# Order of VectorE's work within a group: maximum and new maximum ahead of the accumulation and the second run of counts

### Which function is being tuned?

```python
def _rgat_layer(h, src, dst, edge_type, W, q, k, b):
    n = h.shape[0]
    xw = jnp.einsum('nf,rfg->rng', h, W)
    out_j = xw[edge_type, src]
    out_i = xw[edge_type, dst]
    logits = jax.nn.leaky_relu((out_i @ q + out_j @ k)[:, 0], NEG_SLOPE)
    alpha = _segment_softmax(logits, dst, n)      # exp(logits - max), divided by the sum, per destination
    agg = jax.ops.segment_sum(alpha[:, None] * out_j, dst, num_segments=n)
    return agg + b
```

### What was edited?

In each group DVE's order was: accumulation of the group two back, first run of counts, one-hots (all but the last), maximum, second run of counts (where there is one), new maximum, last one-hot. It becomes: first run of counts, one-hots, maximum, new maximum, accumulation of the group two back, second run of counts, last one-hot. No instruction and no wait is added or removed. A run is in `run_counts` (L991), the accumulation L949, the maximum L961 and L964, the new maximum L973.

```diff
@@ -1017,8 +1017,6 @@
                     for k in range(TURN):
                         g = i * TURN + k
                         lagging = not first or k >= 2
-                        if lagging:
-                            accumulate(g - 2, (k - 2) % TURN, b[k])
                         turn_of = i if k >= 2 else i - 1
                         counts_now = not whole or i >= COUNT_FROM[l]
                         counts_then = lagging and (not whole or turn_of >= COUNT_FROM[l])
@@ -1029,9 +1027,11 @@
                         for j in new[:-1]:
                             tile_one_hots(i, j)
                         maximum(g, k)
+                        new_maximum(g, k)
+                        if lagging:
+                            accumulate(g - 2, (k - 2) % TURN, b[k])
                         for j in ready[1:]:
                             run_counts(turn_of, j)
-                        new_maximum(g, k)
                         for j in new[-1:]:
                             tile_one_hots(i, j)
                         if whole:
```

### Where does the old version spend its time?

The page is one execution under the profiler, slowest core; times in us unless marked ns, Lnnn a source line. Parts: engine busy times, 40 slices in busy tenths (PEclk is TensorE's granted clock), DMA queues, the critical chain, the costliest instruction groups (busy, mean ns, idle before and its releaser), DMA issues.

```text
span 2826.3 us, 69993 instructions
## 1 busy us (share of the span) xinstructions
PE 2142.6 (76%) x13109; PEld 1669.1 (59%) x13110; DVE 1843.0 (65%) x8359; ACT 1259.2 (45%) x3766; POOL 1669.2 (59%) x1823
## 2 busy tenths in 40 slices
PE   5667777777777777786777677777777778999996
PEld 3466566665666666645666566666656655565554
DVE  6677777777777777758777777777777775010102
ACT  3445555555555555534555555555555554010001
POOL 3567777777777777737777777777777770000000
PEclk9779999999998998999999999999999999999998
DMA  5723444444444444464444444444444447747571
GB/s 198 220 69 100 119 117 118 115 118 116 116 119 115 116 117 113 121 225 115 116 116 118 116 118 119 117 115 114 119 115 117 118 117 333 293 196 316 235 311 58
DMA packets 269614, 411.58 MB, mean 146 GB/s; under 512 B 51788, under 2 KB 225670, under 8 KB 266488
## 3 DMA queue, kind: packets, MB, share of 16 engines
q1 hardware_dynamic: 209554, 291.70, 28.8%
q0 software_dynamic: 55440, 116.19, 17.6%
q10 hardware_dynamic: 4566, 3.04, 0.4%
HBM read 252.58 MB, written 158.16 MB: 145 GB/s over the span
## 4 chain that ended last, share of the span: by engine, by line
PE 30%; issue 23%; DVE 23%; DVEq 12%; ACT 8%; DMA 1%; POOL 0%; ACTq 0%; SPq 0%; POOLq 0%
PE bank L1507 14%; DVEq L876 6%; DVE oh_key L981 4%; DVE hT L961 4%; PE bank L1425 4%; PE bank L1410 3%; DVE neg_max L973 3%; ACT hT L1237 3%; ACT shrink L1231 3%; DVE running L991 3%; PE bank L1380 3%; PE bank L1418 2%; DVE here L961 2%; DVE oh_low L979 2%; ACT hT L1229 2%
## 5 line engine op out<-in xcount | busy, mean ns | idle before, releaser
L561 POOL DMA_INDIRECT msg<-table,stage x1664 | 1579.2, 949 | 620.8 <-issue 480.1
L1229 ACT ACTIVATE hT<-hT,neg_max 128x256 f32<-128x256 f32 x832 | 422.3, 508 | 852.5 <-DVE neg_max L973 836.0
L1418 PE MATMUL bank<-ident,hT 128*128 128x128 f32 x1664 | 377.5, 311 | 394.1 <-ACT hT L1229 389.8
L1425 PE MATMUL bank<-msg,hT 128*128 128x130 f32 x3328 | 598.3, 305 | 1.6 <-ACT hT L1242 1.6
L1410 PE MATMUL bank<-ident,msg 128*128 128x128 f32 x3328 | 558.1, 294 | 1.4 <-DMA msg<-table,stage 1.2
L949 DVE SCALAR_TENSOR_TENSOR acc<-acc,shrink,bank 128x130 f32 x832 | 286.7, 345 | 346.5 <-PE bank L1425 276.3
L1418 PEld LDWEIGHTS bank<-ident,hT 128*128 128x128 f32 x1664 | 183.9, 149 | 555.0 <-ACT hT L1229 547.1
L991 DVE SCALAR_TENSOR_TENSOR running<-running,keep,bank 128x200 f32<-128x200 f32 x1188 | 495.7, 417 | 9.5 <-PE bank L1435 0.7
L1410 PEld LDWEIGHTS bank<-ident,msg 128*128 128x128 f32 x3328 | 477.0, 206 | 18.3 <-DMA msg<-table,stage 3.1
L1425 PEld LDWEIGHTS bank<-msg,hT 128*128 128x128 f32 x3328 | 475.5, 205 | 3.1 <-ACT hT L1242 2.5
L961 DVE CUSTOM_DVE_ANT_0 hT<-bank,hT 128x256 f32<-128x256 f32 x832 | 349.1, 420 | 111.0 <-ACT hT L1237 106.8
(11 more groups left out here) (257 smaller groups left out, 1643.2 us busy)
## 6 DMA issues: line engine op xcount, KB each, us to landing
counts<-running SPq DMA_DIRECT2D x1188, 100.0 KB
count_in<-counts SPq DMA_DIRECT2D x24, 4900.0 KB, 14.2
msg<-table,stage POOLq DMA_INDIRECT x1664
table<-rows_out SPq DMA_DIRECT2D x50, 520.0 KB, 2.8
erows<-edge_rows SPq DMA_DIRECT2D x208, 54.0 KB
edge_rows<-H SPq DMA_DIRECT2D x12, 512.0 KB, 4.9
Wsb<-in_L_gnn_W_dram ACTq DMA_DIRECT2D x2, 512.0 KB, 9.3
out_dram<-hN SPq DMA_DIRECT2D x2, 448.0 KB
```

Source lines behind the costliest of these rows:

```text
L561: pool.indirect_dma_start(msg[:, k, t, 0:width], None, source, bass.IndirectOffsetOnAxis(ap=stage[:, column:column + 1], axis=0),).then_in ...
L1229: act.activation(prob[:, k % 2, :], logit[:, k % 2, :], ACT.Exp, bias=neg_max[:, m:m + 1]).then_inc(s.pd, 1)
L1418: ins = pe.transpose(bank[2 + k % 2][:, t * P:(t + 1) * P], prob[:, k % 2, t * P:(t + 1) * P], ident[:, :])
L1425: ins = pe.matmul(bank[4 + k % 2][:, 0:ROW], probT[:, k % 2, t * P:(t + 1) * P], msg[:, k, t, :], start=(t == 0), stop=(t == 1))
```

### How fast was the old version?

| what | value |
|---|---|
| median of 3 runs | 2829.23 us (2827.68 to 2831.7) |
| profiled execution, its own time | 2828.13 us |
| its span | 2826.3 us |
| granted TensorE clock, mean | 0.938 |
| PE busy | 2142.6 us, 76% |
| DVE busy | 1843.0 us, 65% |
| ACT busy | 1259.2 us, 45% |
| POOL busy | 1669.2 us, 59% |
| gathers of the loops (L561), busy | 1579.2 us, 1664 of 949 ns |
| chain that ended last | PE 30%, issue 23%, DVE 23%, DVEq 12%, ACT 8% |

### Faster or slower?

The edit hardly moved the run time (+0.35%).

| | kernel before | changed kernel |
|---|---|---|
| median | 2828.97 us (7 runs, 2823.08 to 2831.99) | 2838.54 us (7 runs, 2833.12 to 2844.56) |
| ratio | | 1.0035, 95% interval 1.0020 to 1.0051 |
| profiled execution, its own time | 2828.13 us | 2833.12 us |
| span | 2826.3 us | 2831.3 us |
| mean granted TensorE clock | 0.938 | 0.947 |

The account below looks back on a forecast made before the run. Bound by an ACT-DVE dependency cycle (some 20.5 us a turn) and POOL's gathers (20.0), nearly equal. 2829 less 60 of POOL waits and 7 of shorter lag gives 2762; allowing for remaining waits, 2768 us, range 2748 to 2808.

Parts of the forecast that it names:

- Maximum to new maximum shrinks from 0.75 to 0.64 us: Two-tile groups: without the second run of counts between the two operations, 0.11 us is saved in every second group.
- The run hides in VectorE's wait for ScalarE: 1.34 us of work against 1.38: Before the next maximum: the moved run fits DVE's 0.28 us wait for ACT, ending at 6.54, ahead of 6.58.
- The accumulation no longer makes the next maximum late, 0.1 us in every second group: Next two-tile group: its accumulation no longer waits for PE's sums ahead of the maximum, which was about 0.1 us late.
- 0.4 us at each turn's start: After DVE's 2.85 us of register loads: the accumulation, 0.43 us to the next start, no longer comes first.
- 1.1 us a turn, so POOL's gathers take over at 20.0 us: Whole turn: the ACT-DVE cycle falls from some 20.5 to 19.4 us, so POOL's gather rate caps the gain.
- The way to be slower that the forecast named: After the new maximum: accumulation and two runs exceed ACT's time by 0.3 us a pair, some 2868 us; slower, chance 0.10.
- The rival that PE is held back by the later run: Follow-up explanation: the later run delays PE's count product and work behind it; run's move alone 2865 to 2890 us.

### Why was the prediction wrong?

The main cause, stated outright: the change fills VectorE, so that it sets the pace in every group where ScalarE had set it in half of them. A second run of counts (VectorE adds a product of one-hot tiles to the running counts) had stood in a hole, between a group's maximum and its new maximum, where it cost 0.11 us; behind the new maximum it costs 0.33 us. In that place there is also a gap: the accumulation, which has waits of its own, starts 0.25 us behind the new maximum, where a one-hot without waits had started after 0.07. The way from the new maximum of a two-tile group to the next maximum went from 1.38 us, set by ScalarE with 0.28 us of VectorE waiting, to 1.55 us, set by VectorE: it waited for ScalarE there 354 times in the kernel before and 10 times in the changed one. So each of the four single-tile groups of a turn takes 2.20 us instead of 2.02. (A turn has 8 groups, numbered 0 to 7 here, the even ones with two tiles of counts; a group's time is that from the new maximum before to its own.)

Point by point:

1. "Maximum to new maximum shrinks from 0.75 to 0.64 us." Right: 0.64 us in the trace. With PE's clock kept high in both orders, groups 2 and 4 became 0.11 us shorter, group 6 not at all; in group 0 it is 0.11 of the 0.18 us won.

2. "The run hides in VectorE's wait for ScalarE: 1.34 us of work against 1.38." This is the step that failed. The forecast added the starts of the old order and let the accumulation stand in the new place at its old price. The measured distances between starts, medians, are 0.25 (new maximum to accumulation), 0.29, 0.34, 0.16, 0.18 and 0.33 us: 1.55. The first term is where it was mis-sized, 0.25 against the 0.08 read from a one-hot in that place. Of these 0.17 us, some 0.06 come because the new maximum itself now has to wait for the old one, with no run between them: behind such a new maximum even a one-hot starts after 0.13 us instead of 0.07. The other 0.11 are the accumulation's three waits: with these put ahead of the new maximum, and nothing else changed, the gap fell to 0.14 us, the stretch to 1.46, single-tile groups to 2.12 us, and the kernel from 2838.5 to 2817.3 us. That is still above the 1.38 of ScalarE, so without the waits the run would not have been hidden either.

   The chain of waits of the changed kernel shows what happens around a new maximum and in the gap (DVEq is VectorE's sequencer; L972 is the new maximum's wait for the old one, L973 the new maximum, L949 the accumulation). Two groups:

```profile
1005.38 0.05 DVEq L972
1005.43 0.05 issue
1005.48 0.17 DVE neg_max L973
...
1007.90 0.06 DVEq L949
1007.96 0.06 issue
1008.02 0.09 DVE acc L949
```

That the gap is short where the new maximum had not waited was measured too: with the run left ahead of it, the accumulation started 0.15 us behind.

3. "The accumulation no longer makes the next maximum late, 0.1 us in every second group." Not found: from a single-tile group's new maximum to the next maximum it took 1.53 us before, filled by VectorE's own work, and takes 1.55 now; the accumulation's wait went, but the gap took its place. With the accumulation alone moved, groups 4 and 6 took 2.29 and 2.29 us, against 2.29 and 2.24.

4. "0.4 us at each turn's start." Missed too: group 0 won 0.18 us, but 0.11 of that is the run's, point 1. With the accumulation's move alone it won 0.05 us, with the run's alone 0.11. One accumulation left the place behind the register loads, but the one of the turn's last group now stands between that group's new maximum and its one-hots, ahead of the loads, and with its gap makes the way from that new maximum to the last one-hot 0.68 us instead of 0.30. With only the first group's accumulation moved, the start won 0.30 us and the kernel took 2812.1 us.

5. "1.1 us a turn, so POOL's gathers take over at 20.0 us." The terms add up to 4 x 0.2 + 0.4, which is 1.2 rather than 1.1. Measured with PE's clock kept high, it is 0.34 us a turn more instead, and POOL never came into play: its waits beyond the usual gap stayed at some 60 us.

6. The forecast had no term for TensorE's clock, and the clock's share is larger than the measured outcome. Behind VectorE's register loads, in which PE ran short of work (busy 0.36 us of 2.00 in one of them), PE works at a granted clock of 0.50 in many turns, and group 2 of such a turn takes 0.8 us longer in the kernel before (3.14 us in 47 of 96 turns, 2.30 in the others), 0.36 us in the changed one (2.56 us in 27 of 95 turns, 2.20 in the others). With products added on PE, 30 a turn, that nobody reads, the clock was 1.00 in the stretch from 600 to 1100 us (0.94 and 0.97 without them), and the groups' medians stayed as they were but for group 2; the kernel before then took 2783.8 us and the changed one 2823.0. So the change costs 1.4%, and the low clock, which hurts the kernel before more, hid about 30 of these 39 us, since without the products the two are 9.6 us apart. That the low stretch falls more into the loads after the change was seen in the traces; why it does was not tested.

   The Trainium skill, page "TensorE: Matmul & The Clock Gate", section "HAM oscillation", says that a loop in which the engine runs dry at each round has its clock lowered and starts every round's work slow; the traces agree in kind, with 0.50 behind the loads and 1.00 once PE had work through them, but it was some of the rounds, 47 of 96, and not each.

The two moves apart: the accumulation's alone gave 0.9975, the run's alone 1.0024, both 1.0035. The run's move is what makes the single-tile groups slow (2.15 to 2.23 us with it alone, 2.02 without). The accumulation's move costs and wins nothing in the sum of the groups' median times outside group 2 (0.05 us won in group 0, 0.05 lost in group 6), since behind the new maximum of a two-tile group it stands in time that VectorE would have waited; its 0.25% came with fewer turns at the low clock, 31 of 96. Next to the run's move the gap is paid in full.

The way to be slower that the forecast named, the stretch behind the new maximum growing longer than ScalarE's time, was the one that came: 0.17 us in each pair, not 0.3, against the 0.11 won at most. The rival that PE is held back by the later run is out: with the run's move alone it would have been 2865 us or more and was 2834.4 us.

### What carries over to other kernels?

A short operation that waits for its predecessor's result leaves a hole in its engine; work put into that hole is nearly free (0.11 us of a run's 0.33 here), and taking it out to shorten the chain costs the rest of it elsewhere, so count the engine's own time from start to start in the new order, not the chain alone. Put an operation without waits behind one that had to wait, or take the waits earlier: an operation with three waits there started 0.25 us behind it, and 0.14 us with the waits taken earlier, about what a one-hot without waits needs there (0.13). Where every turn has a pause for PE, look at its granted clock turn by turn before comparing two orders: here keeping it high took 43 us from one order and some 14 us from the other, where the orders themselves differ by 39.

### What did the runs show of the hardware that was not expected?

PE was given 2,900 more products (13,109 to 16,019 in the page), and the kernel before became 1.5% faster, 2783.8 us, as its clock no longer fell behind the register loads, but for a few turns. Orders of VectorE's work that differ in nothing that PE does had it at the low clock behind the loads in 27 to 71 of some 95 turns. Two gains that were sized without this came out at about half or less: 15 us where 29 or more were expected, 21 where 58 or more were.
